# Splitting six instead of four of the eight chunks of an expert's down product into f32r halves

### What is the reference?

```python
combine = jnp.sum(jax.nn.one_hot(idx, NUM_EXPERTS, dtype=x.dtype) * wts[..., None], axis=1)   # two of 8 experts
h = silu(jnp.einsum('td,efd->tef', xf, w1))      # D = 256 -> FF = 1024
eo = jnp.einsum('tef,edf->ted', h, w2)           # the down product, FF = 1024 -> D = 256
out = jnp.einsum('ted,te->td', eo, combine)
```

### What does the change do?

`KS`, the number of chunks of the down product that are split, goes from 4 to 6. Since `hsT` comes from two PSUM banks of four chunks, ScalarE rounds it in two instructions (four chunks, two chunks) and VectorE takes the low half in two; the copy of the chunks that stay f32 shrinks from four to two and now stands behind the subtractions, and TensorE waits for all three of these before the f32 part. The casts and the subtraction of w2 go from 1024 to 1536 columns. `w2_hi` now covers the place in `x` where `hsT_lo` was, so that `hsT_lo` lies over `zero`, `gsum`, `ones` and `notbefore`, which are carved from one tile and are no longer read by then.

```diff
-KS = KF // 2
+KS = 6
...
-        notbefore = sb("notbefore", [P, P])
-        ones = sb("ones", [P, P])
+        constants = sb("constants", [P, D + SEQ + 2 * P])
+        zero, gsum, ones, notbefore = carve(constants, (D,), (SEQ,), (P,), (P,))
...
-        hsT_lo = split("hsT_lo", [P, KS, P], "x", at=(TILES - HALF) * D)
+        hsT_lo = split("hsT_lo", [P, KS, P], "constants")
...
             def round_hsT(t):
 
-                act.wait_ge(s["hid_T"], 2 * t + 1)
-                if not (isinstance(t, int) and t == 0):
-                    act.wait_ge(s["eo_ps"], t)
-                act.copy(hsT_hi[:].rearrange("p k t -> p (k t)"), pW0[:, :]).then_inc(s["hsT_hi_ready"], 1)
+                for n, cols in enumerate((KF // 2, KS - KF // 2)):
+                    act.wait_ge(s["hid_T"], 2 * t + n + 1)
+                    if n == 0 and not (isinstance(t, int) and t == 0):
+                        act.wait_ge(s["eo_ps"], t)
+                    f = n * (KF // 2)
+                    act.copy(hsT_hi[:, f:f + cols].rearrange("p k t -> p (k t)"), pW[n][:, 0:cols * P])\
+                        .then_inc(s["hsT_hi_ready"], 1)
...
                     if not first:
-                        pe.wait_ge(s["hsT_ready"], 2 * (t - 1) + 2 - n)
+                        pe.wait_ge(s["hsT_ready"], 3 * (t - 1) + 1 + 2 * n)
...
-                pe.wait_ge(s["hsT_ready"], 2 * t + 1)
+                pe.wait_ge(s["hsT_ready"], 3 * (t + 1))
...
-                pe.wait_ge(s["hsT_ready"], 2 * (t + 1))
                 pe.wait_ge(s["w2_ready"], t + 1)
...
             def hid_T(t, first):
 
-                ve.wait_ge(s["hid_T"], 2 * (t + 1))
                 if not first:
                     ve.wait_ge(s["eo_ps"], t)
-                ve.tensor_copy(hsT[:, KS:KF, :].rearrange("p k t -> p (k t)"), pW[1][:, :])\
-                    .then_inc(s["hsT_ready"], 1)
-                ve.wait_ge(s["hsT_hi_ready"], t + 1)
-                ve.tensor_tensor(hsT_lo[:].rearrange("p k t -> p (k t)"), pW[0][:, :],
-                                 hsT_hi[:].rearrange("p k t -> p (k t)").bitcast(F32), ALU.subtract)\
+                for n, cols in enumerate((KF // 2, KS - KF // 2)):
+                    ve.wait_ge(s["hsT_hi_ready"], 2 * t + n + 1)
+                    f = slice(n * (KF // 2), n * (KF // 2) + cols)
+                    ve.tensor_tensor(hsT_lo[:, f].rearrange("p k t -> p (k t)"), pW[n][:, 0:cols * P],
+                                     hsT_hi[:, f].rearrange("p k t -> p (k t)").bitcast(F32), ALU.subtract)\
+                        .then_inc(s["hsT_ready"], 1)
+                ve.tensor_copy(hsT[:, KS:KF, :].rearrange("p k t -> p (k t)"), pW[1][:, (KS - KF // 2) * P:])\
                     .then_inc(s["hsT_ready"], 1)
```

More of the change, by code:

```diff
@@ L129, in build @@
         part = sb("part", [P, 1])
-        zero = sb("zero", [P, D])
         ident = eye[:, 0:P]
@@ L147, in build @@
         xn = sb("xn", [P, HALF, D])
-        gsum = sb("gsum", [P, SEQ])
         xres_h1T = sb("xres_h1T", [P, HALF * D + KD * SEQ])
```

### Where does the old version spend its time?

How to read it: one execution, slowest core, us unless ns; L and a number is a source line. 1 busy time by engine, 2 the same in 40 slices (tenths; PEclk the granted TensorE clock), 3 DMA queues, 4 the chain that set the end, 5 groups by cost and what they waited for, 6 DMA issues and landing times.

```text
span 343.2 us, 6323 instructions
## 1 busy us (share of the span) xinstructions
PE 303.7 (88%) x1684; PEld 256.4 (75%) x1685; DVE 249.4 (73%) x500; ACT 181.4 (53%) x303; POOL 132.3 (39%) x194
## 2 busy tenths in 40 slices
PE   1998999999999899969527999999999999999970
PEld 1887688786887688747324878988899888988860
DVE  3288968387666968297797688888887888788860
ACT  1765643834726633801205775577756776577710
POOL 5440244304541244301117224656454454545431
PEclk9999999989999999989955899999999999999997
DMA  7935997510231005102994112321322222221311
GB/s 245 364 122 163 413 411 254 198 47 0 80 105 62 0 1 184 41 20 82 349 335 132 54 46 33 47 46 31 43 33 36 40 33 43 39 37 31 45 31 15
DMA packets 22652, 36.82 MB, mean 107 GB/s; under 512 B 1760, under 2 KB 17680, under 8 KB 22640
## 3 DMA queue, kind: packets, MB, share of 16 engines
q1 hardware_dynamic: 18656, 31.05, 26.1%
q0 software_dynamic: 3984, 5.64, 9.9%
HBM read 31.64 MB, written 5.04 MB: 107 GB/s over the span
## 4 chain that ended last, share of the span: by engine, by line
PE 66%; DVE 11%; DMA 6%; ACT 6%; issue 5%; SPq 2%; POOL 1%; DVEq 1%; ACTq 0%; POOLq 0%
PE bank L781 29%; PE bank L1056 9%; PE bank L1065 8%; PE bank L883 6%; PE bank L1046 4%; PE bank L899 3%; DMA x<-in_x 3%; DMA xf_s<-xf 2%; PE bank L936 2%; DVE w2s L1246 2%; DVE w2s L1155 2%; PE bank L1022 1%; ACT w2s L653 1%; DVE w2s L1261 1%; SPq L303 1%
## 5 line engine op out<-in xcount | busy, mean ns | idle before, releaser
L781 PE MATMUL bank<-xhT,dense 128*128 128x256 f32 x272 | 62.5, 387 | 0.0
L781 PEld LDWEIGHTS bank<-xhT,dense 128*128 128x128 f32 x272 | 52.3, 195 | 7.6
L1421 DVE TENSOR_TENSOR w_lo<-w1s,w_hi 128x1024 fp32r<-128x1024 f32 x42 | 49.6, 1220 | 4.8 <-ACT w_hi L724 3.8
L724 ACT CAST w_hi<-w1s 128x1024 fp32r x42 | 42.0, 1048 | 10.5 <-DVE tile_ei L1404 9.3
L737 ACT CAST w_hi<-w2s 128x1024 fp32r x20 | 20.9, 1047 | 43.1 <-PE bank L1065 43.0
L543 POOL DMA_INDIRECT out<-xf,idx_out x19 | 31.1, 1635 | 31.8 <-DVE xf L1482 28.5
L1056 PE MATMUL bank<-w2s,xres_h1T 128*128 x160 | 38.0, 380 | 0.9 <-DVE xres_h1T L1436 0.9
L883 PE MATMUL bank<-dense,w2s 128*128 128x256 f32 x128 | 36.3, 423 | 0.0
L781 PE MATMUL bank<-w_hi,xT_hi 128*128 128x512 f32 x80 | 34.3, 428 | 1.7 <-DVE xT_lo L1412 1.6
L525 POOL DMA_INDIRECT xn<-xf_s,idx_in x23 | 26.2, 1138 | 19.3 <-POOL idx_in L522 13.0
L781 PE MATMUL bank<-w_hi,xT_lo 128*128 128x512 f32 x80 | 32.2, 403 | 0.0
(11 more groups left out here) (204 smaller groups left out, 586.6 us busy)
## 6 DMA issues: line engine op xcount, KB each, us to landing
w1s<-in_w1T SPq DMA_DIRECT2D x8, 1024.0 KB, 15.9
w2s<-in_w2T SPq DMA_DIRECT2D x8, 1024.0 KB, 11.0
dense<-da_s SPq DMA_DIRECT2D x8, 512.0 KB, 4.2
w2s<-q_s SPq DMA_DIRECT2D x4, 512.0 KB, 3.9
dense<-in_in_projT SPq DMA_DIRECT2D x1, 1160.0 KB, 6.7
dense<-in_up SPq DMA_DIRECT2D x1, 1024.0 KB, 8.9
dense<-in_down SPq DMA_DIRECT2D x1, 1024.0 KB, 11.5
xf_s<-xf SPq DMA_DIRECT2D x4, 256.0 KB, 2.2
```

What stands on the lines that cost most here:

```text
L724: act.copy(w1_hi[:, par:par + 1, k], w1s[:, bass.ds(e, 1), k]).then_inc(s["w1_hi_ready"], 1)
L781: ins = pe.matmul(out_, l, r, start=(n == 0), stop=(n == len(pairs) - 1))
L1421: ve.tensor_tensor(w1_lo[:, par:par + 1, k], w1s[:, bass.ds(e, 1), k], w1_hi[:, par:par + 1, k].bitcast(F32), ALU.subtract).then_inc(s["w1 ...
```

### How fast was the old version?

| | before |
|---|---|
| median of three runs | 344.25 us |
| the profiled execution, its own time | 345.43 us |
| its span in the trace | 343.2 us |
| granted TensorE clock, mean over the span | 0.954 |
| busy: PE, DVE, ACT, POOL | 88%, 73%, 53%, 39% |
| the chain that ended last, by engine | PE 66%, DVE 11%, DMA 6%, ACT 6% |
| one tile of the loop on the chain | 7.02 us |

### What was predicted before the run?

The prediction took a closed loop of product, casts and subtractions to bound the tile at 8.3 us: 18 x 1.25 = 22.5 us plus some 0.7, 344.25 + 23 = 367, taken as 366 us. Range 357 to 371 us.

### Did it help?

New time over old: 1.0457, so slower.

The kernel takes 359.84 us after the change (median of six runs, 358.63 to 361.13) against 343.85 us before (342.95 to 345.36). The ratio is 1.0457 with an interval of 1.0424 to 1.0490: slower by 16.0 us. The profiled execution took 358.63 us with a span of 356.4 us, against 345.43 and 343.2; its two ends are the fastest run of after and the slowest of before, so the two traces differ by only 13.2 us.

What follows compares the result with a forecast made beforehand.

Steps and rivals of the forecast that it cites:

- TensorE's saving: In the expert loop, two chunks moved from f32 to f32r save 2 x 0.075 = 0.15 us of a 7.02 us tile.
- The closed loop: Expert loop: single-buffered w2_hi and hsT_hi are written only after the previous product; forecast 8.3 us a tile instead of 7.02.
- the sum of what the change adds between the w2 cast and the end of the w2 subtraction: Casts, subtractions and copy before the f32r matmuls: 1.9 us more, so VectorE ends at about 284.7 us.
- cast of w2, 1024 to 1536 columns: ScalarE's rounding of w2 after a down product: grows by half, 0.5 us more.
- subtraction of w2, 1024 to 1536 columns: VectorE's low half of w2 before the f32r matmuls: 0.6 us more, to 1.8 us.
- second hsT subtraction, 256 columns: VectorE's added subtraction for the low half of hsT: 0.41 us more.
- the copy, now behind the subtractions: VectorE's hsT copy, which ran while ScalarE was casting, now stands behind the subtractions: 0.4 us more.
- The price of the ends: Outside the steady tiles: some 0.7 us at the first tile; other tiles of the 18 at 1.25 us each.
- The strongest rival: Expert loop: casts and subtractions fit the spare time, 20 tiles x 0.15 us saved, 341 us; faster by over 0.5%: chance 0.04.

### Why was the prediction right in direction and range, and what in its sum was off?

**The main cause.** In the kernel before and after, the split halves of w2 and hsT for a tile are made only after the down product of the tile before has ended, because they have one buffer each. That makes a loop: product, ScalarE's cast of w2 and of hsT, VectorE's subtractions, next product. With four chunks split, VectorE ended 1.48 us before TensorE was ready for the f32r matmuls, and the loop cost nothing. With six, every part of it grew, the f32r matmuls too, and it takes 7.58 us, more than the 7.02 us that TensorE needed before. A second buffer for the high half of w2 alone, with all work per tile kept (one expert's w2 left out to make room), brought the tile to 6.85 us and the kernel to 345.03 us, ratio 1.0014 (0.9978 to 1.0050) to the kernel before; after the change it is 359.84 us. So the single buffer, and not the amount of work, made the tile longer. By the traces the longer tile is 9.3 us (16 tiles at 0.58) of the 15.3 us between the first cast of w2 and the end of the last product; the other 6.0 us stand in the first three tiles and the last one, where the same longer string has less or nothing to hide behind, and 1.5 of them come from a lower granted clock whose cause is open.

**TensorE's saving was forecast at 0.15 us a tile, and it is there.** With that second buffer the tile is 7.02 - 6.85 = 0.17 us shorter than before. A chunk costs 1.73 / 4 = 0.43 us in f32, and 2.13 / 6 = 0.36 us as three f32r matmuls. The Trainium skill, in "FP8 and Floating Point Precision", section "TensorE Precision Notes", says that true f32 takes four passes through the array; 4 x 256 columns at the full clock of 2.4 GHz would be an estimated 0.43 us, and this trace agrees.

**The closed loop was forecast, with 8.3 us; it is 7.58.** So the mechanism held, but the loss of a tile on before was forecast at 1.25 us and is 0.58, less than half. TensorE was to wait 1.3 us a tile for VectorE; its tile is 7.58 - 6.85 = 0.73 us longer than its own work. The step that failed in size is the sum of what the change adds between the w2 cast and the end of the w2 subtraction: forecast 1.9 us, measured 5.01 - 3.64 = 1.37 us. Term by term:

| term | forecast | measured |
|---|---|---|
| cast of w2, 1024 to 1536 columns | 0.5 | 1.48 - 1.05 = 0.43 |
| subtraction of w2, 1024 to 1536 columns | 0.6 | 1.75 - 1.22 = 0.53 |
| second hsT subtraction, 256 columns | 0.41 | 1.02 - 0.69 = 0.33 |
| the copy, now behind the subtractions | 0.4 | 0.08 |

The first three are a little cheaper than I took them: the second hsT subtraction starts 0.08 us before the first one ends (two of 0.69 and 0.41 us take 1.02), and an instruction half as wide again takes less than half as much again. The Trainium skill gives, in "VectorE: DVE Perf Modes", section "The TRN2 errata — SBUF-src ops pay a fixed extra latency per instruction", (N + 151) / 0.96 ns for an f32 `tensor_tensor`; an estimate by it is 1.22 us for 1024 columns and 1.76 for 1536, and the trace has 1.22 and 1.75. The fourth term was the largest miss. The copy lasts 0.41 us, but it starts 0.08 us before the subtraction ahead of it ends, and the w2 subtraction starts 0.08 us before the copy ends. So 288.24 - 287.99 = 0.25 us lie between the two subtractions, where the kernel before had VectorE idle for 0.17 us: 0.08 us more. With the copy put back ahead of the subtractions the tile took 7.52 us instead of 7.60 and the kernel 360.11 us, no different from 359.84. These four terms are 0.53 of the 0.7 us; the matmuls are another 0.08 (2.52 us with start and end, forecast 2.6), and the way from VectorE to TensorE (0.05 us) and the rounding of the sum are the rest.

**The price of the ends was too low.** The forecast counted 18 tiles at 1.25 us and 0.7 us for the first one. Beside the 16 tiles measured that leaves 2 x 1.25 + 0.7 = 3.2 us for the ends, and they took 6.0. The first three tiles cost 2.5 us more, 2.15 of them between the second and the third cast of w2, where VectorE still finishes the feed-forward block between its subtractions. The last tile cost 3.5 us more: no hidden product stands there to hide the string, so the f32r matmuls of the last product start 343.15 - 338.09 = 5.06 us after the cast of w2 instead of 3.78 (1.28 us), six more of them take 0.74 us, and a granted clock of 0.57 makes the 18 take 3.93 us instead of 2.42 (1.51 us). The clock was no part of the forecast.

**Luck in the number.** The 16 tiles were forecast at 20.0 us and gave 9.3; the ends at 3.2, and gave 6.0. The two errors partly cancel. With the ends as forecast the kernel would have taken some 344.25 + 9.3 + 3.2 = 356.8 us, just under the range of 357 to 371. The direction was forecast for the right reason; that 359.84 us fell into the range owes something to luck.

**The strongest rival, 341 us because the string fits into the spare time,** had 1.48 us of spare time for 1.37 us of longer casts and subtractions and 0.87 us by which the f32 part, behind which they hide, is shorter: 2.24 us, or 0.76 too much, and the tile is 0.73 us longer than TensorE's own 6.85. With five chunks split instead of six it does fit, and the tile is 6.94 us, TensorE's own. But that kernel took 348.24 us, ratio 1.0118 (1.0068 to 1.0167): 1.3 us gained in 16 tiles, 3.5 us lost at the first and last ones by its trace. The remaining 1.7 us to the median are in no trace, as the profiled run was the fastest. Even where the loop has room, this change doesn't pay.

**Which matmuls stand behind the split decides much of the loss.** With all casts and subtractions of six chunks kept, but only 12 f32r matmuls behind them and four f32 chunks ahead (the product then reads other data), the tile was 7.20 us on average instead of 7.60 and the kernel 351.83 us instead of 359.84. An f32 chunk runs while the split is being made; an f32r chunk has to wait for it. That those 7.20 us aren't 7.02 lies, by the trace, in the low half of the next input, which VectorE has ready too late in every other tile, so that the hidden product starts 0.3 us late; this was not tried by itself.

### What carries over to other kernels?

When work is moved from one form to another, ask not only which form is cheaper on the engine that limits, but which one can start earlier: here two chunks went from the part that ran while the split was being made to the part that waits for it. Where preparation and use share a single buffer, add up the whole round (use, prepare, use) and compare it with the limiting engine's tile, as the spare time there is the only budget; a second buffer for one link of it can be enough, as here. Price the first and the last round apart: there the preparation has nothing to hide behind.

### What did the runs show of the hardware?

- TensorE's granted clock fell in the last product. In the kernel before, TensorE waited 0.88 us there for its copy, and the clock stayed at 1.00 up to the end of the product. After the change it waited 2.75 us ahead of the f32 part, the granted clock was 1.00 in the 2.6 us up to 343.10 and 0.57 in the next 4.0 us, near the lower level of 1.2 GHz, though TensorE was busy for 3.92 of them. Matmuls went from 0.12 us start to start to 0.21 us, and the product cost 1.5 us more. The length of the pause alone does not decide it. The clock fell too with the second buffer (pauses of 1.73 us ahead of the f32 part and 0.43 ahead of the f32r part; 0.59, 3.78 us), with the copy put ahead of the subtractions (0.63 and 2.51 us; 0.50) and with five chunks (2.54 us; 0.50 already in the f32 part). But with four f32 chunks and 12 f32r matmuls behind all the splitting work TensorE waited the same 2.75 us, and the clock stayed at 1.00 to the end. What makes the difference is open; each of these is one trace. "TensorE: Matmul & The Clock Gate" of the Trainium skill, in "Part 1: The HAM clock gate (the "warmup" mystery)", says that the clock has these two levels and that a spell of idling leads to the lower one. The granted clocks of 1.00 and 0.50 agree with the levels; on the idling the traces agree only in part, as the one with 2.75 us and no fall shows.
- A short instruction in a dependent string can be nearly free: the 0.41 us copy cost 0.08 us, as it stood where VectorE had paused for 0.17 us and overlapped its neighbours by 0.08 us on either side.
- The copy cannot simply be moved: it reads the PSUM bank that ScalarE rounds, so in that experiment ScalarE waits for it. "PSUM — Partial Sum Buffer" of the Trainium skill, section "PSUM bank collisions raise a hardware error", says that two engines may not access one bank in the same partitions at the same time, reads included; no run here shows it.
